# A post-norm attention and expert kernel: moving one store, one load and one rounding

## The chip, the cores and the metric

The kernel runs on one core of a Trainium2 chip. The metric is the device time of one execution in microseconds (us), the median over several executions. Five engines run their own lists of instructions side by side and wait for each other by semaphores: TensorE (PE in the profile, with its weight loads as PEld), VectorE (DVE), ScalarE (ACT), GpSimd (POOL) and SyncE (SP). In this kernel SP issues every DMA, in the order in which its list has them. An instruction that waits holds back everything behind it on its own engine.

## The reference

The input is x of shape (8, 512, 256): 8 batches of 512 rows. One layer is computed, in float32:

```
q   = (x @ wq_a + b) @ wq_b + b            # 16 heads, 128 plain + 64 rotary columns each
ckv = x @ wkv_a + b                        # 64 latent columns + 64 rotary key columns
k, v = heads of (ckv[:64] @ wkv_b + b)     # 16 heads, 128 + 128 columns
s   = (q . k) / sqrt(128); p = softmax(s)  # per head, 512 x 512
x1  = layernorm(x + concat(p @ v) @ wo + b)
out = layernorm(x1 + experts(x1))          # 2 shared units, 6 of 8 routed units, hidden width 128
```

## The kernel before

The work has two stages. The first makes attention and the first layer norm for all batches and leaves x1 in DRAM; the second, the experts, reads it back. The change touches the first stage alone.

**Steps.** Heads are taken in pairs, 8 pairs in a batch, 64 in all. `walk` (line 271) calls a function `step` once for each pair on each compute engine; here "step 3" of a batch is the one that makes the scores of pair 3. The work on one pair is spread over six steps. A step makes the scores of its own pair (S), prepares the query of the next pair (Q), finishes the transposes of the pair before (R, one step back), multiplies the probabilities of the pair two steps back with the values (T), scales the result of three steps back (U), projects that of four steps back (O), and, where that pair was the batch's last, does the residual, the statistics and the layer norm (O and N, which fall into steps 3 and 4 of the next batch). Steps 6 and 7 also make the latents, keys and values of the next batch.

**Inside a step** there are four blocks k = 0 to 3 (two per head). PE makes the scores of a block in three rounded products (lines 503 to 505: high by high, high by low, low by high). DVE takes the row maximum (983), ACT the exponentials (763), DVE transposes them in 32 x 32 squares (935). Between the blocks PE runs the products of the next query (437), the projection (480 to 482) and the products with the values (467).

**The next query.** Each pair's query has two parts, one for each head. For the first, DVE takes the product from its bank and turns it (926, `query_first`), POOL adds the rotated half (1209), ACT rounds the sum to the high part q_hi (727, `query_high(Q, 0)`), and POOL subtracts it to get the low part q_lo (1204). The second goes by ACT's `query_evac` (723), two POOL operations (1213, 1215), ACT's `query_high(Q, 1)` and POOL again. PE's scores of the next step wait for the first q_lo at block 0. In ACT's list `query_evac` stands ahead of the exponentials of block 2, and `query_high(Q, 0)` behind them:

```
for k in range(BLOCKS):
    if k == 2 and Q is not None:
        query_evac(Q)
    ...                                # the two exponentials of block k
    if k == 2:
        ...
        if Q is not None:
            query_high(Q, 0)
```

**Regrouping.** After the transposes a pair's probabilities lie in squares that have to change partitions. `regroup` (319) does it by DMA: it waits for the pair's inverse sums (`inv_turned`, 321), writes them to DRAM (322), waits for the last transpose, issues 16 copies of 128 KB inside the SBUF (328) and two loads that spread the inverse sums (335). The regrouping of pair p is issued in step p+1, and PE reads the result in step p+2, between blocks 1 and 2 (`values_of`, 457, wait on `pt_set`).

**SP's order around the change.** SP starts with the weights and regroups pairs 0 to 3 of batch 0. Its loop over b then issues, in this order: the load of the next batch's transposed rows `x_t` (350); the regroupings of pairs 4 to 7 of batch b; those of pairs 0 to 3 of batch b+1; a wait for the residual and the load of the rows for the next residual, `x_b` (356); and `x1_out` (342 to 344), which waits until POOL has finished the layer norm of batch b (`x1_set`) and stores it. The layer norm is POOL's last work in step 4 of batch b+1 (`normalise_rows`, 1185 to 1188). Behind the loop SP goes on with pairs 4 to 7 of the last batch and with the loads of the second stage. The buffer `x_t` is free once the latents of a batch are made (`proj[1]`, in step 6).

Of the kernel before, what the change touches and what calls it, by code (L numbers as in the profile page):

```python
# [29 lines left out]
BATCH, SEQ, DIM = 8, 512, 256  # L30
HEADS, NOPE, ROPE, VHD = 16, 128, 64, 128
RANK = 64
PAIRS = HEADS // 2
# [14 lines left out]
def program(nc, t, out):  # L48
    ctx = ExitStack()
    with ctx:  # L50
        def sb(name, shape, dt=F32):
            return ctx.enter_context(nc.sbuf_tensor(name, shape, dt))

        def sem(name):
            return ctx.enter_context(nc.semaphore(name))

        def sems(name, n):
            return [sem(f"{name}{i}") for i in range(n)]
# [38 lines left out]
        x_t = sb("x_t", [P, DC, SEQ])  # L97
# [81 lines left out]
        xt_loaded, x_loaded = sem("xt_loaded"), sem("x_loaded")  # L179
        proj, v_turned = sems("proj", 2), sem("v_turned")  # L180
# [121 lines left out]
        def _(sp):  # L302
# [16 lines left out]
            def regroup(S):  # L319

                sp.wait_ge(inv_turned, S.n2)
                sp.dma_start(inv_dram[S.buf], inv_t[:]).then_inc(inv_stored, 16)
                sp.wait_ge(turned[3], S.n2)
                sp.wait_ge(pv, S.n2)
                sp.wait_ge(u_raw_set, S.n2)
                for pi in range(4):
                    for g in range(4):
                        sp.dma_start(probs_t[32 * g:32 * g + 32, S.buf, pi * 1024:(pi + 1) * 1024],  # L328
                                     turn_b[32 * pi:32 * pi + 32, S.buf, g * 1024:(g + 1) * 1024])\
                            .then_inc(pt_set[S.buf], 16)  # L330

                sp.wait_ge(inv_stored, S.count("stored", S.b * 128 + 16 * S.pair + 16))
                for h in range(2):
                    rows = inv_dram[S.buf].rearrange("(i c) q -> i (c q)", i=4)[:, h * P:h * P + P]
                    sp.dma_start(inv_b[64 * h:64 * h + 64, S.buf].rearrange("p (i c) -> p i c", i=4),
                                 rows.rearrange("(a i) c -> a i c", a=1).to_broadcast([64, 4, P]))\
                        .then_inc(inv_loaded[S.buf], 16)

            for p in range(4):
                regroup(Item(sp, 0, p))  # L340

            def x1_out(b, made):
                sp.wait_ge(x1_set, made)
                sp.dma_start(x1_dram[b], z[:].rearrange("p t d -> p (t d)")).then_inc(x1_stored, 16)

            with sp.Fori(0, BATCH - 1) as b:

                nb, made = sp.snap(b + 1), sp.snap(b + 2)
                sp.wait_ge(proj[1], nb)
                sp.dma_start(x_t[:], t["xT"][:, :, bass.ds(nb * SEQ, SEQ)]).then_inc(xt_loaded, 16)  # L350
                for p in range(4, PAIRS):
                    regroup(Item(sp, b, p))
                for p in range(4):
                    regroup(Item(sp, nb, p))
                sp.wait_ge(z_set, made)
                sp.dma_start(x_b[:], t["x"][nb]).then_inc(x_loaded, 16)
                x1_out(b, made)
            last = BATCH - 1

            sp.wait_ge(proj[1], BATCH)  # L360
            sp.wait_ge(x1_stored, 32)
            sp.dma_start(y_tok.rearrange("p t d -> p (t d)"), x1_dram[0]).then_inc(y_loaded, 16)
            for p in range(4, PAIRS - 1):
                regroup(Item(sp, last, p))

            sp.wait_ge(pt_set[0], 1024 * BATCH)
            sp.dma_start(raw_sh, t["w_sh"]).then_inc(fw_loaded, 16)
# [334 lines left out]
        def _(act):  # L702
            act.wait_ge(m_made, 1)
            act.wait_ge(q_loaded, 16 * 2)
            for k in range(2):
                m4 = bank[k][:].rearrange("p (a s j) -> p a s j", s=2, j=64)
                act.copy(wq_raw[:, 4 * k:4 * k + 4, 0, 64:128], m4[:, :, 0, :])
                last = act.copy(wq_raw[:, 4 * k:4 * k + 4, 1, 0:64], m4[:, :, 1, :])
# [5 lines left out]
            def query_latents(L):  # L714
                act.wait_ge(proj[0], L.b1)
                act.activation(lat[RANK:P], q_bank[0:RANK], ACT.Identity, bias=b_a[0:RANK, 0:1]).then_inc(cq_raw_set, 1)
                act.wait_ge(cq_raw_set, L.b1)
                act.copy(cq[RANK:P], lat[RANK:P]).then_inc(cq_hi_set, 1)

            def query_evac(Q):  # L720
                act.wait_ge(qproj[1], Q.n1)
                act.wait_ge(q_lo_set[1], Q.n1)
                act.activation(roped[:, 1], q_bank[:], ACT.Identity, bias=b_q[:, Q.pair, 1:2]).then_inc(q_evac[1], 1)

            def query_high(Q, h):
                act.wait_ge(q_added[h], Q.n2 if h else Q.n1)
                act.copy(q_hi[:, Q.buf, h], roped[:, h]).then_inc(q_hi_set[h], 1)  # L727

            def key_high(V, h):
                act.wait_ge(k_full, V.b1)  # L730
                if h == 0:
                    act.activation(k_hi[:, 0], k_rope[:], ACT.Identity, scale=SCALE).then_inc(k_hi_set[0], 1)
                else:
                    act.activation(k_hi[0:RANK, 1], k_rope[ROPE:P], ACT.Identity, scale=SCALE)
                    act.activation(k_hi[RANK:P, 1], k_rope[0:ROPE], ACT.Identity, scale=SCALE).then_inc(k_hi_set[1], 1)

            def values_in(T):
                act.wait_ge(v_next_set, T.b1)
                act.wait_ge(pv, T.after(3))
                act.copy(v_lat[:], v_next[:]).then_inc(v_set, 1)  # L740

            def u_high(U):
                act.wait_ge(u_raw_set, U.after(4))
                act.wait_ge(o_done, U.n1)
                act.copy(u_hi[:, U.buf], u_raw[:]).then_inc(u_hi_set, 1)  # L745

            def g_high(r):
                act.wait_ge(g_made, r + 1)
                act.copy(g_hi[:, 4 * r:4 * r + 4, :], z_bank[:].rearrange("p k (a n) -> p (k a) n", a=2))\
                   .then_inc(g_hi_set, 1)  # L750

            def step(S, Q, R, T, U, O, N, latents=None, values=None):
                if T is not None and T.pair == 0:
                    values_in(T)
                for k in range(BLOCKS):
                    if k == 2 and Q is not None:
                        query_evac(Q)
                    act.wait_ge(rowmax[k], S.n1)

                    act.wait_ge(turned[(k + 2) % BLOCKS], S.n1)  # L760
                    for m in range(2):
                        j = 2 * k + m
                        e = act.activation(probs[:, k % 2, m * SEQ:(m + 1) * SEQ], s_bank[k % 2][:, m], ACT.Exp,  # L763
                                           bias=neg_max[:, S.buf, j:j + 1], accum_out=sums[:, S.buf, j:j + 1])
                    e.then_inc(exp_done[k], 1)
                    if k == 0:
                        if U is not None:
                            u_high(U)
                    if k == 1 and values is not None:

                        act.wait_ge(scores[1], S.n1)
                        key_high(values, 0)
                    if k == 2:
                        if O is None and S.pair < 2:
                            g_high(S.pair)
                        if Q is not None:
                            query_high(Q, 0)
                        if latents is not None:
                            query_latents(latents)
                        if values is not None:  # L780

                            act.wait_ge(scores[3], S.n1)
                            key_high(values, 1)
                    if k == 3:
                        if Q is not None:
                            query_high(Q, 1)
# [8 lines left out]
            key_high(first, 1)  # L795

            items = walk(act, step)

            u_high(items[5])
# [537 lines left out]
```

## Time and profile before

| | |
|---|---|
| median of 3 runs | 1351.28 us (1350.61 to 1352.27) |
| the profiled execution | 1353.33 us |
| its span from the first to the last instruction | 1351.5 us |
| PE busy | 1209.0 us, 89% |
| DVE, ACT, POOL busy | 77%, 52%, 51% |
| mean granted TensorE clock | 0.967 |
| copies of the regroupings | 1024 of 128 KB |

The profile cuts the span into 40 slices. The first 30 or so are the first stage, some 122 us to a batch; the rest is the second stage. The granted clock is given as a share of full speed: 1.00 is 2.4 GHz, 0.5 is 1.2 GHz. An idle time is named with what ended it: "<-POOL q_lo L1204" means that the instruction started when line 1204 on POOL had written q_lo.

### The profile page before, as it was taken

The page shows a single profiled execution, that of the slowest core. Times are in us where ns is not written, and L with a number is a line of the kernel's source. Part 1 is how long each engine was busy: PE and PEld are TensorE (multiplying, and loading weights), DVE is VectorE, ACT ScalarE, POOL GpSimd, SP SyncE. Part 2 cuts the span into 40 slices and gives each one's busy share as a digit, 9 for nine tenths or more (in the row PEclk, how much of TensorE's full clock was granted, in tenths as well). Part 3 has the DMA queues.
Part 4 walks back from the last instruction along what each step waited for, and adds up shares of the span by engine and source line. Part 5 has one row for each costly group of instructions (what it writes and reads, how often), then busy time and mean ns, then how long its engine had stood idle before and what let it go on. Part 6 is the DMA issues. An engine that isn't in the chain of part 4 may idle for free.

```text
span 1351.5 us, 18873 instructions
## 1 busy us (share of the span) xinstructions
PE 1209.0 (89%) x5680; PEld 790.8 (59%) x5680; DVE 1038.7 (77%) x1382; ACT 699.2 (52%) x1582; POOL 691.5 (51%) x510
## 2 busy tenths in 40 slices
PE   6889999899899989998998999899874999999996
PEld 4545555455455545554554555455442888888885
DVE  2688989799788969887896989698855466766764
ACT  2456555465556545654554555465534445445442
POOL 1355566555655555574555566555623244444354
PEclk8899999999999989998999999899997999999998
DMA  6277677677757776776777576677784011001100
GB/s 246 47 165 187 143 178 176 167 171 171 192 137 182 168 189 138 179 180 153 166 167 202 137 177 172 160 170 177 190 207 146 16 48 47 30 32 47 47 32 32
DMA packets 107405, 188.15 MB, mean 139 GB/s; under 512 B 29800, under 2 KB 67056, under 8 KB 106736
## 3 DMA queue, kind: packets, MB, share of 16 engines
q1 hardware_dynamic: 107376, 187.80, 56.4%
q8 instruction: 14, 0.23, 0.1%
q14 instruction: 15, 0.12, 0.0%
HBM read 44.06 MB, written 9.44 MB: 40 GB/s over the span
## 4 chain that ended last, share of the span: by engine, by line
PE 32%; DVE 23%; issue 17%; POOL 11%; SPq 10%; ACT 4%; DMA 3%; DVEq 0%; POOLq 0%; ACTq 0%
SPq L328 8%; DVE arena L935 8%; DVE neg_max L983 4%; PE s_bank L605 3%; PE s_bank L607 3%; PE s_bank L606 3%; POOL q_lo L1204 3%; POOL roped L1209 3%; PE u_bank L467 3%; PE s_bank L503 2%; DVE roped L926 2%; DMA arena<-arena 2%; DVE rot L920 2%; PE s_bank L504 2%; PE s_bank L505 2%
## 5 line engine op out<-in xcount | busy, mean ns | idle before, releaser
L763 ACT ACTIVATE arena<-s_bank,neg_max 128x512 f32<-128x512 f32 x512 | 347.4, 684 | 249.3 <-DVE neg_max L983 248.3
L983 DVE TENSOR_REDUCE neg_max<-s_bank 128x2 f32<-128x1024 f32 x256 | 308.7, 1206 | 105.5 <-PE s_bank L505 103.7
L935 DVE STREAM_TRANSPOSE arena<-arena 128x1024 f32<-128x1024 f32 x256 | 315.5, 1232 | 16.8 <-DMA arena<-arena 16.6
L1204 POOL TENSOR_TENSOR q_lo<-roped,q_hi 128x512 fp32r<-128x512 f32 x128 | 166.5, 1300 | 284.3 <-ACT q_hi L727 284.3
L467 PE MATMUL u_bank<-arena,v_lat 128*64 128x512 f32 x1024 | 267.8, 624 | 38.4 <-DMA arena<-arena 38.3
L503 PE MATMUL s_bank<-k_hi,q_hi 128*128 128x512 f32 x512 | 231.0, 451 | 33.5 <-POOL q_lo L1204 32.6
L503 PEld LDWEIGHTS s_bank<-k_hi,q_hi 128*128 128x128 f32 x512 | 98.3, 192 | 196.2 <-issue 113.0
L505 PE MATMUL s_bank<-k_hi,q_lo 128*128 128x512 f32 x512 | 205.6, 401 | 0.0
L504 PE MATMUL s_bank<-k_lo,q_hi 128*128 128x512 f32 x512 | 205.3, 401 | 0.0
L1243 POOL TENSOR_TENSOR u_lo<-arena,u_hi 128x512 fp32r<-128x512 f32 x64 | 89.8, 1403 | 166.3 <-ACT u_hi L828 165.4
L437 PE MATMUL q_bank<-cq,wq_split 128*128 128x512 f32 x384 | 128.9, 417 | 22.8 <-DVE v_next L914 10.9
L467 PEld LDWEIGHTS u_bank<-arena,v_lat 128*64 128x64 f32 x1024 | 57.5, 137 | 147.3 <-issue 99.4
L727 ACT CAST q_hi<-roped 128x512 fp32r<-128x512 f32 x128 | 79.0, 617 | 122.5 <-POOL roped L1215 117.4
L1209 POOL TENSOR_TENSOR roped<-roped,rot 64x512 f32<-64x512 f32 x64 | 81.7, 1277 | 102.3 <-DVE roped L926 102.3
L1199 POOL TENSOR_TENSOR u_lo<-u_raw,u_hi 128x512 fp32r<-128x512 f32 x64 | 81.6, 1275 | 76.9 <-ACT u_hi L745 76.9
L505 PEld LDWEIGHTS s_bank<-k_hi,q_lo 128*128 128x128 f32 x512 | 98.7, 193 | 23.3
L504 PEld LDWEIGHTS s_bank<-k_lo,q_hi 128*128 128x128 f32 x512 | 99.1, 194 | 17.9 <-issue 3.3
L1141 DVE SCALAR_TENSOR_TENSOR arena<-arena 128x512 f32<-128x512 f32 x64 | 53.4, 836 | 71.4 <-ACT arena L841 60.2
L763 ACT ACTIVATION_READ_ACCUMULATOR arena<-s_bank,neg_max 128x1 f32 x512 | 100.1, 196 | 0.0
L437 PEld LDWEIGHTS q_bank<-cq,wq_split 128*128 128x128 f32 x384 | 65.9, 194 | 52.3 <-DVE rot L920 17.0
L838 ACT ACTIVATE arena<-s_bank,b_pre 128x512 f32<-128x512 f32 x64 | 44.1, 689 | 93.6 <-PE s_bank L607 93.3
L1215 POOL TENSOR_TENSOR roped<-roped,rot 64x512 f32<-64x512 f32 x64 | 86.5, 1351 | 5.0
(147 smaller groups left out, 2151.9 us busy)
## 6 DMA issues: line engine op xcount, KB each, us to landing
arena<-arena SPq DMA_DIRECT2D x1024, 128.0 KB, 2.3
inv_b<-inv_scratch SPq DMA_DIRECT2D x128, 128.0 KB, 3.4
x_t<-in_xT SPq DMA_DIRECT2D x8, 512.0 KB, 4.6
x_b<-in_x SPq DMA_DIRECT2D x8, 512.0 KB, 4.5
x_scratch<-z SPq DMA_DIRECT2D x8, 512.0 KB, 2.7
x_t<-x_scratch SPq DMA_DIRECT2D x8, 512.0 KB, 3.8
x_b<-x_scratch SPq DMA_DIRECT2D x8, 512.0 KB, 3.3
out<-z SPq DMA_DIRECT2D x8, 512.0 KB, 3.2
```

Source lines behind the costliest of these rows:

```text
L328: sp.dma_start(probs_t[32 * g:32 * g + 32, S.buf, pi * 1024:(pi + 1) * 1024], turn_b[32 * pi:32 * pi + 32, S.buf, g * 1024:(g + 1) * 1024])\
L437: mm = pe.matmul(q_bank[:], wq_split[:, Q.pair, s, c * P:(c + 1) * P], cq[:], start=(s == 0), stop=(s == 1))
L467: mm = pe.matmul(u_bank[64 * h:64 * h + 64, :], v_lat[:, kt], rhs, start=(kt == 0), stop=(kt == TT - 1))
L503: pe.matmul(dst, q_hi[:, S.buf, h, cols], k_hi[:, h], start=True, stop=False)
L504: pe.matmul(dst, q_hi[:, S.buf, h, cols], k_lo[:, h], start=False, stop=False)
L505: mm = pe.matmul(dst, q_lo[:, S.buf, h, cols], k_hi[:, h], start=False, stop=True)
L763: e = act.activation(probs[:, k % 2, m * SEQ:(m + 1) * SEQ], s_bank[k % 2][:, m], ACT.Exp, bias=neg_max[:, S.buf, j:j + 1], accum_out=sums ...
L935: dve.transpose(rows[:, k // 2, 8 * (k % 2):8 * (k % 2) + 8], probs[:, k % 2].rearrange("p (a g c) -> p a g c", a=8, g=4)).then_inc(turned ...
L983: dve.tensor_reduce(neg_max[:, S.buf, 2 * k:2 * k + 2], s_bank[k % 2][:], AX.X, ALU.max, negate=True).then_inc(rowmax[k], 1)
L1204: pool.tensor_tensor(q_lo[:, Q.buf, h], roped[:, h], q_hi[:, Q.buf, h].bitcast(F32), ALU.subtract)\
L1209: pool.tensor_tensor(roped[0:ROPE, 0], roped[0:ROPE, 0], rot[0:ROPE], ALU.add).then_inc(q_added[0], 1)
L1243: pool.tensor_tensor(h_lo[:, SLOT[u]], hidden[:, u % 2], h_hi[:, SLOT[u]].bitcast(F32), ALU.subtract)\
```

## The change

Three things move; no operation is added or taken away.

1. The store of the layer norm (`x1_out`) is issued behind the regrouping of pair 5 of the following batch, no longer ahead of that of pair 4.
2. The load of the next batch's `x_t` is issued behind the regrouping of pair 0, no longer ahead of that of pair 4. The load of `x_b` stays where it was, behind pair 3 (so it now is the last thing ahead of pair 4). SP's loop runs from pair 6 of a batch to pair 5 of the next, six times, and its seventh turn is written out behind it without an `x_t` load. In the last batch the second stage's first load (`y_tok`, into the buffer of `x_t`) comes behind pair 5 instead of ahead of pair 4.
3. ACT issues `query_high(Q, 0)` directly behind `query_evac`, ahead of the exponentials of block 2.

```diff
+            def rows_in(b, made):
+                sp.wait_ge(proj[1], made)
+                sp.dma_start(x_t[:], t["xT"][:, :, bass.ds(b * SEQ, SEQ)]).then_inc(xt_loaded, 16)
+
+            regroup(Item(sp, 0, 0))
+            rows_in(1, 1)
-            for p in range(4):
+            for p in range(1, 6):
                 regroup(Item(sp, 0, p))
 ...
-            with sp.Fori(0, BATCH - 1) as b:
-
-                nb, made = sp.snap(b + 1), sp.snap(b + 2)
-                sp.wait_ge(proj[1], nb)
-                sp.dma_start(x_t[:], t["xT"][:, :, bass.ds(nb * SEQ, SEQ)]).then_inc(xt_loaded, 16)
-                for p in range(4, PAIRS):
+            def batch(b, nb, made, more):
+
+                for p in range(6, PAIRS):
                     regroup(Item(sp, b, p))
-                for p in range(4):
+                regroup(Item(sp, nb, 0))
+                if more:
+                    rows_in(made, made)
+                for p in range(1, 4):
                     regroup(Item(sp, nb, p))
                 sp.wait_ge(z_set, made)
                 sp.dma_start(x_b[:], t["x"][nb]).then_inc(x_loaded, 16)
+                for p in range(4, 6):
+                    regroup(Item(sp, nb, p))
                 x1_out(b, made)
+
+            with sp.Fori(0, BATCH - 2) as b:
+                batch(b, sp.snap(b + 1), sp.snap(b + 2), True)
+            batch(BATCH - 2, BATCH - 1, BATCH, False)
             last = BATCH - 1
 ...
-            for p in range(4, PAIRS - 1):
-                regroup(Item(sp, last, p))
+            regroup(Item(sp, last, PAIRS - 2))
 ...
                     if k == 2 and Q is not None:
                         query_evac(Q)
+                        query_high(Q, 0)
 ...
-                        if Q is not None:
-                            query_high(Q, 0)
```

## Rows read from the trace of the kernel before

**Rows 1.** Waits, longest first: engine, line, waited for, total us, times, longest.

```profile
PE u_bank L467 <- DMA arena<-arena: 38.3, 14, 4.9
PE s_bank L503 <- POOL q_lo L1204: 32.6, 46, 2.4
```

**Rows 2.** Stretches: bounds, us, busy us (instructions) per engine, PEclk, DMA share, GB/s.

```profile
169.21:899.37 730.16, 665.36 (x2857) 384.28 (x2857) 622.79 (x733) 405.22 (x997) 417.71 (x312) 0.98 0.72 169
534.58:547.92 13.34, 12.96 (x58) 7.63 (x58) 11.54 (x14) 7.99 (x21) 7.70 (x6) 1.00 0.78 175
561.26:589.85 28.59, 26.36 (x116) 15.25 (x117) 26.74 (x37) 16.23 (x41) 15.37 (x12) 1.00 0.73 167
589.85:603.90 14.05, 12.90 (x58) 7.69 (x59) 11.63 (x14) 8.42 (x22) 12.37 (x9) 1.00 0.67 186
603.90:656.68 52.78, 46.07 (x186) 26.16 (x187) 41.99 (x47) 26.51 (x64) 26.48 (x19) 0.94 0.69 160
122.86:169.21 46.35, 43.70 (x187) 24.80 (x187) 42.20 (x48) 27.43 (x68) 26.82 (x19) 1.00 0.68 157
954.52:1004.55 50.03, 41.46 (x189) 25.24 (x189) 35.80 (x42) 23.96 (x61) 28.78 (x21) 0.97 0.78 193
```

**Rows 3.** Timeline of SP, batch 4: start us, us, engine, line, operation, what, count.

```profile
540.54 0.33 SPq L322 DMA_DIRECT2D inv_scratch<-inv_t  x1
540.99 10.10 SPq L328 DMA_DIRECT2D arena<-arena  x16
551.22 1.30 SPq L335 DMA_DIRECT2D inv_b<-inv_scratch  x2
...
594.59 0.38 SPq L356 DMA_DIRECT2D x_b<-in_x  x1
599.53 0.36 SPq L344 DMA_DIRECT2D x_scratch<-z  x1
600.52 0.63 SPq L350 DMA_DIRECT2D x_t<-in_xT  x1
```

**Rows 4.** Timeline of DVE: the inverse sums of pair 4, batch 4, turned.

```profile
595.45 0.21 DVE L943 STREAM_TRANSPOSE inv_t<-inv 128x32 f32<-128x32 f32 x1
```

**Rows 5.** Timeline of PE, batches 0 and 4; in brackets idle us before, what ended it.

```profile
128.83 0.65 PE L467 MATMUL u_bank<-arena,v_lat 128*64 128x512 f32 x2 [0.58 <-DMA arena<-arena]
...
547.92 0.50 PE L503 MATMUL s_bank<-k_hi,q_hi 128*128 128x512 f32 x1 [0.39 <-POOL q_lo L1204]
...
553.25 0.65 PE L467 MATMUL u_bank<-arena,v_lat 128*64 128x512 f32 x2
...
575.62 0.50 PE L503 MATMUL s_bank<-k_hi,q_hi 128*128 128x512 f32 x1 [1.44 <-POOL q_lo L1204]
...
589.85 0.49 PE L503 MATMUL s_bank<-k_hi,q_hi 128*128 128x512 f32 x1 [0.48 <-POOL q_lo L1204]
...
603.90 0.50 PE L503 MATMUL s_bank<-k_hi,q_hi 128*128 128x512 f32 x1 [1.15 <-POOL q_lo L1204]
...
614.19 1.12 PE L467 MATMUL u_bank<-arena,v_lat 128*64 128x512 f32 x2 [4.92 <-DMA arena<-arena]
```

**Rows 6.** Page, part 6: DMA issues, count, KB each, us to landing.

```profile
arena<-arena SPq DMA_DIRECT2D x1024, 128.0 KB, 2.3
```

**Rows 7.** Timelines of ACT and POOL, steps 1 and 5 of batch 4.

```profile
544.57 0.69 ACT L763 ACTIVATE arena<-s_bank,neg_max 128x512 f32<-128x512 f32 x1 [0.79 <-DVE neg_max L983]
...
545.91 0.61 ACT L727 CAST q_hi<-roped 128x512 fp32r<-128x512 f32 x1
...
546.60 1.27 POOL L1204 TENSOR_TENSOR q_lo<-roped,q_hi 128x512 fp32r<-128x512 f32 x1 [2.97 <-ACT q_hi L727]
...
600.58 1.27 POOL L1209 TENSOR_TENSOR roped<-roped,rot 64x512 f32<-64x512 f32 x1
```

**Rows 8.** Lines 976 and 908: duration ns min/median/max, first and last start us.

```profile
L976 DVE TENSOR_SCALAR var_e<-mv x8: 170/1019/1024, 212.0 to 1036.4; 128x4 f32<-128x4 f32 x8
...
L908 DVE SCALAR_TENSOR_TENSOR k_lo<-k_rope,k_hi x24: 648/1291/1692, 29.8 to 885.8; 64x512 fp32r<-64x512 f32 x16, 128x512 fp32r<-128x512 f32 x8
```

## The prediction

> **What bounds the kernel now.** I read the waits first [rows 1]. PE, the busiest engine, loses 38.3 us to the regrouping copies in 14 waits, the longest 4.9, and 32.6 us to q_lo in 46 waits of at most 2.4. Next come stretches cut at the first scores of a step [rows 2]. Six batches take 730.16 us, so 121.69 each. A plain step (step 1) takes 13.34, step 2 the same; steps 3 and 4 together 28.59, step 5 14.05; what is left for steps 6, 7 and 0 is 121.69 - 2 x 13.34 - 28.59 - 14.05 = 52.37. Batch 0 does the same three steps in 46.35. The granted clock is the second difference: 0.94 in the long stretch, 1.00 in batch 0's.
>
> SP's timeline shows the cause [rows 3]. The inverse sums of pair 4 are turned at 595.66 [rows 4], but SP has stood since 594.97 waiting for the layer norm; its store goes out at 599.53, the load of `x_t` at 600.52, and pair 4 only at 601.15. PE stands 4.92 us for the copies and runs on at 614.19 [rows 5], then partly at 1.2 GHz.
>
> In the plain steps two things end almost together. PE waits 0.39 for q_lo [rows 5]. The copies are hardly earlier than needed: sixteen from 540.99 take SP 10.10 [rows 3], so the last goes out at 550.5 and lands 2.3 later [rows 6], at 552.8; PE reads at 553.25 [rows 5]. The slack is 0.45.
>
> **The change, part by part.** The sum is made against the profiled execution, 1353.33 us (span 1351.5 and 1.8 around it); the median of the runs is 2.05 lower.
>
> *Store and load off the place ahead of pair 4.* Pair 4 then starts with its inverse sums, some 5.5 us earlier. Batch 0 is the nearest row for what remains: there no store waits, the `x_t` load alone lies ahead of pair 4, and PE waits 0.58 [rows 5]. In the changed kernel `x_b`, as large, lies there. So I take batch 0's stretch whole, 0.58 included: 52.37 - 46.35 = 6.02 per batch. The bounds are 6.6 (no wait) and, if the load costs what the whole stall costs now, 0. Where the moved DMAs go: the store now follows pair 5, whose successor is issued a long step later; layer norm is finished by then, so the wait is none. The `x_t` load goes between pairs 0 and 1. SP holds a regrouping for 552.52 - 540.54 = 11.98 [rows 3], and with 0.63 for the load it needs 12.6 to 12.8 of a step that falls to about 12.95: it fits by 0.2. Its bytes lie ahead of pair 1's copies, and PE may wait the same 0.6 in step 3; but there DVE is the bound (below), so I price it at nothing. If DVE gave no cover it would be 0.6 per batch, 4 us. The `x_b` issue, 0.38, ends with about 0.2 to spare before pair 4 is due.
>
> *q_hi earlier.* ACT idles 0.79 before the exponentials at 544.57, so `query_evac` ended at 543.78; q_hi ran at 545.91 [rows 7]. It takes 0.61, which fits into that idle time, so in plain steps the exponentials start as before. q_lo comes 2.1 earlier, and each q_lo wait of PE in rows 5 (0.39 to 1.44) is shorter than that. What is late next differs:
> - Starts of steps 1, 2 and 3, 0.39 each: the next to be late are the copies, with 0.45. I take 0.35 each, 1.05 per batch (bounds 0 and 1.17).
> - Start of step 4, 1.44: nothing. DVE is busy 26.74 of the 28.59 us of steps 3 and 4 [rows 2]; it also has the residual and the statistics, and scores that come earlier only wait for it.
> - Start of step 5, 0.48: gained whole, since q_lo alone ends that wait.
> - Start of step 6, 1.15: in step 5 POOL comes to the first query behind the layer norm, at 600.58, and ends at 601.85 [rows 7]. ACT now stands until then ahead of the exponentials of block 2. q_hi (0.61) and two exponentials (0.69 each, less overlap) end at 603.8, and PE's next scores, which need them too, started at 603.90 [rows 5]: the wait costs nothing even if POOL comes no earlier. It will come earlier, as its list starts from an earlier q_lo in step 4. I take 1.0 (bounds 0 and 1.15).
>
> *POOL's operations beside other DVE operations.* Line 976, on DVE's full stretch of steps 3 and 4, takes 1.02 in seven of eight cases and 0.17 in the last, at 1036.4, when POOL has nothing to do; line 908 takes 0.65, 1.29 and 1.69 [rows 8]. The long ones end with a POOL operation of the second query part. With the first q_lo 2.1 us earlier, that operation is over before 976 starts: 0.85 per batch. For 908 some of the long cases fall away (three in a batch, excess up to 1.04 each), but the first, now free, comes beside the earlier q_lo; I take 0.4 (bounds -0.6 and 1.7). The Trainium skill, page "SBUF — State Buffer", section "Who interferes with whom", has the rule: VectorE with two SBUF inputs and GpSimd share one port pair under an exclusive lock, and the later one waits for the whole operation. The durations fit that [rows 8]; the rule also speaks against the change, since other operations now collide, and that is the second rival.
>
> *Sums.* A middle batch: 6.02 + 1.05 + 0.48 + 1.0 + 0.85 + 0.4 = 9.8; six of them 58.8.
> Batch 7: two plain gaps 0.7, step 5's start 0.48, line 976 0.85, together 2.0. From its step 5 on, 50.03 us pass until PE reads pair 6 [rows 2]. Now: step 5 13.05 (14.05 - 1.0), step 6 13.4 (12.95, and 0.45 for the copies behind `x_b`), so step 7 starts at 26.45. SP is then the bound: pair 5 is issued 5.95 into step 6, at 19.0, holds SP to 31.0; store, `y_tok` load and their waits take 1.05; pair 6 goes out at 32.05 and lands 12.3 later, plus 0.4 for the bytes ahead: 44.8. Gain 5.2; with 2.0 that is 7.2.
> Batch 0: 0.58 + 0.35 + 0.4 in steps 6 to 0, less up to 0.8 for `x_t` ahead of its pair 1: 0.5.
> Together 66.5. 1353.33 - 66.5 = 1286.8, and 2.05 lower as a median: **1285 us**. The second stage is untouched.
>
> **Rivals.**
> 1. *The copies are the floor everywhere.* The slack is 0.45, any delay of the copies eats it, and the earlier q_hi brings nothing. For it: the slack is as small as the gap it should free. Against: SP's issue is steady, 10.10 for sixteen. Of each batch 1.05 + 0.48 + 1.0 + 0.85 + 0.4 = 3.8 is lost, seven times 26: 1311. That the rounding does not do what it says is the same case.
> 2. *The lock moves.* In steps 6 and 7 DVE forms latents, keys and their low parts with two SBUF inputs, and these now meet POOL's earlier operations. Three more collisions at up to 1.04 [rows 8] on DVE's chain, seven times: 22 us, 1307. For it: DVE is the bound from the key to the next query. Against: today's collisions there fall away at the same time.
> 3. *Slower: the stall is copied.* The regrouping copies queue behind 512 KB in two places of each batch, ahead of pair 1 and ahead of pair 4, and each stops PE and drops its clock as the store does now, 6.02. Fourteen times that is 84: 1369. It is slower than before from 66.5 / 14 = 4.75 a place. Against: batch 0's 0.58 behind the same size. The Trainium skill, page "DMA: Bandwidth & Descriptors", section "Queues, rings and completion order", says that each DMA engine consumes descriptors in ring order, so the copies do stand behind the whole load; batch 0's row shows how little of it PE sees.
>
> **How the numbers follow.** The forecast has 0.71, the first rival 0.12, the second 0.13, the third 0.02; 0.02 is left for more than forecast. The forecast's own range is 1275 to 1298: the bounds of the wait behind `x_b` (4 up or down), the plain gaps (7 and 1), 908 (7 and 9), step 6's start (7 and 1), not all at once. For 8 in 10 I reach towards the first two rivals: 1273 to 1308. A measurement of this kernel tells about 0.2%, 2.7 us, from no change. Faster by more 0.96, within 0.02, slower 0.02.
>
> **What would show it.** In the profile after: PE's wait for the copies falls from 38.3 to under 10, with none over 1.5, and PE's wait for q_lo from 32.6 to under 6; the granted clock is 1.00 through steps 6, 7 and 0, which take about 45.5; SP's store no longer has pair 4 behind it; line 976 has a median near 0.17. The sum is wrong where a plain step stays at 13.3 with PE waiting for the copies (first rival), where 908, 894 (`cq`) or 901 (`k_rope`) are long and steps 7 and 0 grow (second), or where PE waits over 4 us behind `x_t` or `x_b` (third). A batch should take about 111.9.

## The result, and the profile after

The changed kernel takes 1287.15 us (median of 4 runs, 1285.22 to 1287.87); the kernel before took 1350.94 us beside it (1349.93 to 1352.27). The ratio is 0.9516, its 95% interval 0.9493 to 0.9540. The forecast was 1285 us, with a range of 1273 to 1308.

| | before | after |
|---|---|---|
| the profiled execution, us | 1353.33 | 1287.63 |
| its span, us | 1351.5 | 1285.8 |
| PE busy, us and share | 1209.0, 89% | 1194.9, 93% |
| mean granted TensorE clock | 0.967 | 0.976 |
| six batches, stretch between first scores of step 1 | 730.16 | 671.32 |

The first view is the page: busy time of the engines, and the chain that ended last, by engine.

```profile
PE 1194.9 (93%) x5680; PEld 788.5 (61%) x5680; DVE 1022.6 (80%) x1382; ACT 700.0 (54%) x1582; POOL 692.5 (54%) x510
...
PE 49%; DVE 19%; SPq 13%; issue 8%; DMA 5%; ACT 4%; POOL 1%; DVEq 0%; POOLq 0%; ACTq 0%
```

PE's busy time fell by 14 us although it does the same 5680 products: they ran more of their time at the higher clock (0.976 on the mean, 0.967 before). POOL's share of the chain is 1% (11% before), and SP's queue rose from 10% to 13%. So POOL's low parts no longer hold the end, and SP's issue of copies does so more.

The second view is the waits, in the same columns as [rows 1], and of the page's part 5 the line of the scores that wait for q_lo (idle time before the group, and the part of it that q_lo ended, stand last).

```profile
PE u_bank L478 <- DMA arena<-arena: 26.8, 20, 5.3
...
L514 PE MATMUL s_bank<-k_hi,q_hi 128*128 128x512 f32 x512 | 228.3, 446 | 4.3 <-POOL q_lo L1214 2.4
```

PE's wait for q_lo is gone: 32.6 us became 2.4. Its wait for the copies is not: 38.3 became 26.8, in 20 places where it was 14. That is the first sign that a term of the forecast did not hold.

The third view is the stretches, cut as in [rows 2] (columns as there), in the order: six batches; a plain step; steps 3 and 4; step 5; steps 6, 7 and 0 of batch 4; the same three of batch 0; from step 5 of batch 7 until PE reads pair 6.

```profile
165.44:836.76 671.32, 651.05 (x2858) 381.13 (x2857) 609.60 (x733) 406.08 (x997) 418.33 (x313) 0.99 0.78 184
504.18:517.15 12.97, 12.95 (x61) 7.70 (x59) 11.57 (x14) 8.12 (x21) 7.72 (x7) 1.00 0.80 184
530.02:557.21 27.19, 26.30 (x119) 15.23 (x117) 25.81 (x37) 16.13 (x41) 15.41 (x13) 1.00 0.78 180
557.21:570.16 12.95, 12.90 (x60) 7.71 (x58) 11.56 (x14) 8.12 (x21) 11.27 (x9) 1.00 0.86 208
570.16:614.86 44.70, 43.19 (x188) 24.90 (x186) 41.00 (x48) 26.93 (x66) 27.62 (x21) 1.00 0.75 176
121.76:165.44 43.68, 43.09 (x189) 24.79 (x187) 40.91 (x48) 27.03 (x66) 26.50 (x20) 1.00 0.70 160
889.79:938.14 48.35, 39.92 (x191) 24.26 (x189) 36.25 (x42) 24.64 (x63) 27.25 (x20) 0.99 0.86 207
```

The plain step is now 12.95 of PE's work in 12.97, and step 5 is 12.90 in 12.95: nothing is left to gain there without taking work from PE. Six batches gained 730.16 - 671.32 = 58.84. What remains of the 65.7 between the two profiled executions lies in front of them (they begin at 165.44 and no longer at 169.21, 3.77) and behind them (449.0 to the end of the span, 452.1 before, 3.1).

The fourth view is SP's timeline in batch 4 (columns as in [rows 3]), then the two places where PE reads pair 4 behind its load of `x_b`, in batches 1 and 4.

```profile
562.43 0.45 SPq L362 DMA_DIRECT2D x_b<-in_x  x1
563.07 0.33 SPq L322 DMA_DIRECT2D inv_scratch<-inv_t  x1
563.50 10.35 SPq L328 DMA_DIRECT2D arena<-arena  x16
...
588.23 0.45 SPq L350 DMA_DIRECT2D x_scratch<-z  x1
```

```profile
239.93 1.11 PE L478 MATMUL u_bank<-arena,v_lat 128*64 128x512 f32 x4 [2.41 <-DMA arena<-arena]
...
576.76 1.08 PE L478 MATMUL u_bank<-arena,v_lat 128*64 128x512 f32 x4 [1.19 <-DMA arena<-arena]
```

SP is out of the way in time: `x_b` goes out, and pair 4 follows within 0.7 us, where the store and its wait used to stand [rows 3]. The store (line 350) now goes out behind pair 5. Yet PE stands for pair 4 in every batch, by 2.41, 2.13, 1.68, 1.19, 1.06, 1.39 and 1.05 us in batches 1 to 7. In batch 4 the last of the sixteen copies was issued at 573.26 and landed 3.5 later, where the median landing is 2.3; PE went on at 576.76.

The fifth view is ACT around block 2 of a plain step, as in [rows 7].

```profile
513.37 0.61 ACT L738 CAST q_hi<-roped 128x512 fp32r<-128x512 f32 x1
514.16 0.69 ACT L775 ACTIVATE arena<-s_bank,neg_max 128x512 f32<-128x512 f32 x1 [0.18 <-DVE neg_max L993]
```

The rounding takes 0.61 of the 0.79 that ACT idled there [rows 7], and 0.18 of idle time is left: the exponentials still start when DVE's maximum is ready.

The last view is the busy time of four lines of DVE (busy us, mean ns of one, and idle time before), of the kernel before and of the changed one; it stands for the question of the locks [rows 8].

```profile
L908 DVE SCALAR_TENSOR_TENSOR k_lo<-k_rope,k_hi 64x512 fp32r<-64x512 f32 (+1 forms) x24 | 28.1, 1171 | 7.9 <-ACT k_hi L735 4.5 <-ACT k_hi L732 3.1
L894 DVE TENSOR_TENSOR cq<-lat,cq 64x512 fp32r<-64x512 f32 x8 | 10.7, 1343 | 4.3 <-ACT cq L718 4.3
L976 DVE TENSOR_SCALAR var_e<-mv 128x4 f32<-128x4 f32 x8 | 7.3, 911 | 0.3
L901 DVE TENSOR_TENSOR k_rope<-k_rope,lat 64x512 f32<-64x512 f32 x8 | 7.1, 890 | 0.3
```

```profile
L918 DVE SCALAR_TENSOR_TENSOR k_lo<-k_rope,k_hi 64x512 fp32r<-64x512 f32 (+1 forms) x24 | 19.8, 825 | 7.9 <-ACT k_hi L746 4.5 <-ACT k_hi L743 3.1
L904 DVE TENSOR_TENSOR cq<-lat,cq 64x512 fp32r<-64x512 f32 x8 | 11.8, 1478 | 4.3 <-ACT cq L729 4.3
L986 DVE TENSOR_SCALAR var_e<-mv 128x4 f32<-128x4 f32 x8 | 1.4, 170 | 0.3
L911 DVE TENSOR_TENSOR k_rope<-k_rope,lat 64x512 f32<-64x512 f32 x8 | 5.5, 684 | 0.3
```

The statistics line fell from 0.91 to 0.17 each, the low parts of the keys from 28.1 us to 19.8 in all, `k_rope` lost its long case, and `cq` takes a little longer. Per batch that is 0.74 for the statistics and (8.3 + 1.6 - 1.1) / 8 = 1.1 for the rest.

### The profile page after: what moved, and what is told of

Read it like the earlier page. It is cut to its first block, busy times and chain, and to the rows that moved or that the text cites. A ratio compares the mean times of both kernels' runs of the same rounds, so it can differ in the third digit from the quotient of the medians.

```text
span 1285.8 us, 18841 instructions
## 1 busy us (share of the span) xinstructions
PE 1194.9 (93%) x5680; PEld 788.5 (61%) x5680; DVE 1022.6 (80%) x1382; ACT 700.0 (54%) x1582; POOL 692.5 (54%) x510
## 4 chain that ended last, share of the span: by engine, by line
PE 49%; DVE 19%; SPq 13%; issue 8%; DMA 5%; ACT 4%; POOL 1%; DVEq 0%; POOLq 0%; ACTq 0%
SPq L328 12%; PE u_bank L478 9%; DVE arena L945 7%; PE s_bank L514 5%; DVE neg_max L993 4%; PE s_bank L516 4%; PE s_bank L515 4%; PE q_bank L448 4%; PE s_bank L616 4%; DMA arena<-arena 4%; PE s_bank L618 4%; PE s_bank L617 4%; PE z_bank L633 1%; PE z_bank L635 1%; PE z_bank L634 1%
## 5 line engine op out<-in xcount | busy, mean ns | idle before, releaser
L478 PE MATMUL u_bank<-arena,v_lat 128*64 128x512 f32 x1024 | 264.7, 618 | 27.2 <-DMA arena<-arena 26.8
L1214 POOL TENSOR_TENSOR q_lo<-roped,q_hi 128x512 fp32r<-128x512 f32 x128 | 171.0, 1336 | 161.3 <-ACT q_hi L738 161.3
L514 PE MATMUL s_bank<-k_hi,q_hi 128*128 128x512 f32 x512 | 228.3, 446 | 4.3 <-POOL q_lo L1214 2.4
L1219 POOL TENSOR_TENSOR roped<-roped,rot 64x512 f32<-64x512 f32 x64 | 82.1, 1283 | 115.5 <-DVE roped L936 115.5
L1223 POOL TENSOR_TENSOR roped<-roped,rope 64x512 f32<-64x512 f32 x64 | 83.8, 1309 | 9.2
```

The lines of the kernel that those rows point to most:

```text
L478: mm = pe.matmul(u_bank[64 * h:64 * h + 64, :], v_lat[:, kt], rhs, start=(kt == 0), stop=(kt == TT - 1))
L514: pe.matmul(dst, q_hi[:, S.buf, h, cols], k_hi[:, h], start=True, stop=False)
L1214: pool.tensor_tensor(q_lo[:, Q.buf, h], roped[:, h], q_hi[:, Q.buf, h].bitcast(F32), ALU.subtract)\
L1223: pool.tensor_tensor(roped[RANK:P, 1], roped[RANK:P, 1], rope[RANK:P, 1], ALU.mult).then_inc(q_cos, 1)
```

## The experiments

Two theories stood at the start. The first is the forecast's: three causes that add up (a store in SP's way, a late low part, locks), each removed at its own place, and a small wait behind `x_b`. The rival: the bytes of a load ahead of a regrouping, not the time that SP loses, set when the copies land, and with the earlier rounding nothing hides them any more. The lengths of steps below are means over batches 1 to 6, cut at the first scores of each step as above.

**1. SP's new order alone** (`sp_only`). The changed kernel with the rounding where it was:

```diff
                     if k == 2 and Q is not None:
                         query_evac(Q)
-                        query_high(Q, 0)
 ...
                     if k == 2:
 ...
+                        if Q is not None:
+                            query_high(Q, 0)
```

> The changed order on SP with the old place of the rounding. Sum theory: each batch loses again what the earlier rounding gave, 3.8 us by the prediction's terms (1311) and 4.8 by the lengths in the trace of after (1321). So 1311 to 1321, with line 976 back at 1.02, the q_lo waits back at 0.39 to 1.44, and steps 6, 7 and 0 near batch 0's 46.35. Floor theory (the copies bound every step, the rounding brings nothing): 1287 to 1290.

Measured: 1312.34 us, ratio 0.9703 (0.9682 to 0.9725). Its six batches and its waits:

```profile
166.88:859.05 692.17, 653.30 (x2856) 377.30 (x2857) 622.36 (x733) 405.71 (x997) 419.03 (x312) 1.00 0.76 179
```

```profile
PE s_bank L514 <- POOL q_lo L1215: 31.4, 50, 2.4
...
PE u_bank L478 <- DMA arena<-arena: 9.3, 10, 4.0
```

A batch takes 692.17 / 6 = 115.36, 6.33 less than before, against the 6.02 that the forecast had for it; every step but 6 and 7 stays as it was. The striking row is the last one: with `x_b` in the same place as in the changed kernel, PE waits 9.3 us in all for the copies, not 26.8, and step 6 takes 16.2, not 18.24. The bytes are the same. Two things differ. PE starts step 6 about 1.05 later, held 1.15 by q_lo. And the copies of pair 4 land earlier: the last of them 18.6 us behind the first scores of step 5 (20.6 in batch 3), and not 19.3 to 21.1. SP's timeline shows `x_b` and the copies of pair 4 in batches 4 and 3 of this run, and PE's read of pair 4 in batch 3:

```profile
573.18 0.45 SPq L362 DMA_DIRECT2D x_b<-in_x  x1
...
574.77 10.52 SPq L328 DMA_DIRECT2D arena<-arena  x16
...
458.65 0.45 SPq L362 DMA_DIRECT2D x_b<-in_x  x1
...
459.68 10.21 SPq L328 DMA_DIRECT2D arena<-arena  x16
```

```profile
473.31 1.08 PE L478 MATMUL u_bank<-arena,v_lat 128*64 128x512 f32 x4 [1.21 <-DMA arena<-arena]
```

In batch 4 the load has 574.77 - 573.18 = 1.59 before the first copy, and the last copy lands 2.4 behind its issue; in the changed kernel it has 563.50 - 562.43 = 1.07, and the last copy takes 3.5. In batch 3 SP is late, its copies start 0.8 later in the step, the load has 1.03, the last copy takes 4.0, and PE waits 1.21 although it comes to pair 4 as late as in the other batches. So the later start of PE hides only a part. Worked out from these times, it alone would leave some 0.6 of the changed kernel's mean wait of 1.64, and the earlier landing alone some 0.3. These two are estimates; no run separates the two causes.

**2. The early rounding alone** (`round_only`). The kernel before with the one line moved:

```diff
                     if k == 2 and Q is not None:
                         query_evac(Q)
+                        query_high(Q, 0)
 ...
-                        if Q is not None:
-                            query_high(Q, 0)
```

> The old order on SP with the new place of the rounding. Sum theory: the stall ahead of pair 4 stays, about 6 us in each of seven batches, and the rounding gives its 3.8 to 4.8: 1317 to 1325. A second reading: POOL reaches the layer norm earlier too (its list starts from an earlier q_lo), the store goes out up to 1.7 us sooner and the stall shrinks by as much: down to 1306. Floor theory: 1351.

Measured: 1312.99 us, ratio 0.9711 (0.9687 to 0.9735). The stretches (six batches; steps 6, 7 and 0 of batch 4) and SP's timeline around pair 4 of another batch:

```profile
163.88:859.20 695.32, 660.39 (x2858) 384.29 (x2856) 609.82 (x733) 406.37 (x997) 418.07 (x313) 0.98 0.75 178
576.72:626.82 50.10, 45.54 (x189) 26.04 (x187) 41.08 (x48) 26.94 (x66) 27.58 (x21) 0.93 0.70 161
```

```profile
685.14 0.38 SPq L356 DMA_DIRECT2D x_b<-in_x  x1
687.87 0.36 SPq L344 DMA_DIRECT2D x_scratch<-z  x1
```

A batch takes 115.89, 5.80 less than before, where the rounding's terms of the forecast make 3.78. By steps the 5.80 are 1.63 in step 0, 0.37 and 0.42 in steps 1 and 2, 1.38 in steps 3 and 4, 0.94 in step 5, 0.81 in step 6 and 0.25 in step 7. Two of these were priced too low: step 0 (the key lines on DVE, below) and step 6. In step 6 the stall itself is shorter, since POOL comes to the layer norm earlier: the store goes out 2.73 behind `x_b` here and 4.94 behind it before [rows 3]. That this is the cause was not tested by a run of its own.

Alone, the parts gain 6.33 + 5.80 = 12.13 a batch; together they gain 9.80. So 2.33 of a batch is lost where they meet.

**3. Only the store moved away from pair 4** (`store_only`). The changed kernel, with the load of `x_t` directly behind that of `x_b` (in batch 0 behind pair 3):

```diff
-                regroup(Item(sp, nb, 0))
-                if more:
-                    rows_in(made, made)
-                for p in range(1, 4):
+                for p in range(4):
                     regroup(Item(sp, nb, p))
                 sp.wait_ge(z_set, made)
                 sp.dma_start(x_b[:], t["x"][nb]).then_inc(x_loaded, 16)
+                if more:
+                    rows_in(made, made)
                 for p in range(4, 6):
```

> As the changed kernel, but the x_t load directly behind the x_b load, ahead of pair 4, instead of between pairs 0 and 1. If the copies' DMA engines are nearly full, a load ahead of them is a backlog that they carry to the last copy: 512 KB more, as much again as x_b's own 1.1 to 2.4 us in step 6, and a fallen clock in more batches: 1300 to 1315, with step 3 shorter or equal. If the rings have room and drain within the sixteen copies: 1288 to 1292.

Measured: 1310.15 us, ratio 0.9689 (0.9663 to 0.9715). Steps 6, 7 and 0 of batch 4, and PE at pair 4:

```profile
579.58:629.23 49.65, 45.63 (x188) 26.04 (x187) 41.12 (x48) 26.91 (x66) 27.57 (x21) 0.93 0.71 168
```

```profile
588.65 1.97 PE L478 MATMUL u_bank<-arena,v_lat 128*64 128x512 f32 x4 [3.66 <-DMA arena<-arena]
```

SP does not wait for the layer norm here but issues two loads, 1 MB, ahead of pair 4, whose regrouping starts 0.7 later for the second of them. PE waits 3.66, the granted clock of the stretch is 0.93 (0.94 with the stall), and a batch takes 115.73. Most of what the store's wait cost can be had from two loads alone, without any wait of SP.

**4. `x_b` behind pair 4** (`xb_behind4`):

```diff
+                regroup(Item(sp, nb, 4))
                 sp.wait_ge(z_set, made)
                 sp.dma_start(x_b[:], t["x"][nb]).then_inc(x_loaded, 16)
-                for p in range(4, 6):
-                    regroup(Item(sp, nb, p))
+                regroup(Item(sp, nb, 5))
```

> As the changed kernel, but the x_b load behind pair 4's regrouping instead of ahead of it. Backlog theory: the wait of 1.1 to 2.4 us in step 6 goes, pair 5 has over 4 us of slack for the load, step 6 is 16.0 in every batch, no clock falls there: 1271 to 1276. If the wait comes from the copies' own landing and not from the load: 1285 to 1288.

Measured: 1273.68 us, ratio 0.9413 (0.9390 to 0.9437). Stretches and waits:

```profile
163.71:821.11 657.40, 647.87 (x2859) 378.42 (x2857) 608.42 (x733) 406.44 (x997) 417.93 (x313) 1.00 0.80 188
558.99:602.41 43.42, 43.07 (x189) 24.77 (x187) 40.88 (x48) 27.00 (x66) 27.62 (x21) 1.00 0.77 187
```

```profile
PE u_bank L478 <- DMA arena<-arena: 13.8, 13, 3.4
```

A batch takes 109.57, 12.12 less than before: the sum of the two parts alone. Step 6 takes 16.00. The same load ahead of pair 5 costs nothing, because pair 5 is issued in step 6, which is three microseconds longer than the step 5 in which pair 4 is issued.

**5. Half of `x_b`** (`xb_half`), in the changed kernel's place:

```diff
-                sp.dma_start(x_b[:], t["x"][nb]).then_inc(x_loaded, 16)
+                sp.dma_start(x_b[:, 0:2], t["x"][nb, :, 0:2]).then_inc(x_loaded, 16)
```

> As the changed kernel, but only half of x_b is loaded (256 KB, two of its four row blocks); the other half keeps batch 0's rows, so the residual is left wrong in part. Backlog theory (bytes ahead of the copies are carried to the last copy): the lateness of pair 4, 1.2 to 2.9 us over the plain 12.3, halves; step 6 falls from a mean of 18.2 to about 16.9, no clock falls there: 1277 to 1281. If a load costs by being there (its issue and its own latency, whatever its size): 1285 to 1288.

Measured: 1273.68 us, ratio 0.9425 (0.9396 to 0.9455). Steps 6, 7 and 0 of batch 4:

```profile
559.65:603.25 43.60, 43.18 (x188) 24.91 (x187) 40.89 (x48) 27.01 (x66) 27.62 (x21) 1.00 0.75 177
```

This version leaves two of the four row blocks of `x_b` unloaded. The number of instructions and SP's order are those of the changed kernel; only the bytes are halved, and the stretch falls from 45.67 to 43.68 on the mean of six batches, 0.26 above what it is with `x_b` out of the way. So it is the bytes, and the cost is not in proportion to them (0.26 for half, 2.25 for the whole). The Trainium skill, page "DMA: Bandwidth & Descriptors", section "Queues, rings and completion order", says that each DMA engine takes its descriptors in ring order; by that rule a load issued ahead stands in front of every copy behind it, and the traces agree (in batch 4 PE waits 3.66 us behind 1 MB in experiment 3, 1.19 behind 512 KB in the changed kernel, 0.08 behind 256 KB here).

**6. The late rounding in step 3 alone** (`late_in_3`), to tell the lock on the statistics from the wait for q_lo at the start of step 4:

```diff
-                        query_high(Q, 0)
+                        if S.pair != 3:
+                            query_high(Q, 0)
 ...
+                        if Q is not None and S.pair == 3:
+                            query_high(Q, 0)
```

> As the changed kernel, but in step 3 of each batch the rounding of the first query stands behind the exponentials again. Lock theory: line 976 meets POOL's operation again, 1.02 instead of 0.17, on DVE's full stretch: steps 3 and 4 together 0.85 longer, about 28.1, and 1293 in all; the q_lo wait of 1.4 at the start of step 4 is back and costs nothing of its own. If that wait is what the rounding gained there: 28.7 and 1297. If neither is on the path: 27.3 and 1287.

Measured: 1291.18 us, ratio 0.9551 (0.9517 to 0.9585). Steps 3 and 4 of batch 4, and the statistics line (duration in ns, min/median/max):

```profile
529.31:557.38 28.07, 26.34 (x118) 15.24 (x116) 26.65 (x37) 16.22 (x41) 15.44 (x13) 1.00 0.77 176
```

```profile
L989 DVE TENSOR_SCALAR var_e<-mv x8: 170/1024/1039, 207.7 to 972.9; 128x4 f32<-128x4 f32 x8
```

The line is back at 1.02, DVE's busy time grows by 26.65 - 25.81 = 0.84, and the two steps by 28.07 - 27.19 = 0.88 (on the mean of six batches by 28.07 - 27.31 = 0.76). The wait for q_lo at the start of step 4, 1.44 before [rows 5], came back in part only, 0 to 0.94 in the six batches; the two steps take 28.03 in a batch without it and 28.04 in the one with 0.94, so it costs nothing of its own, as forecast. The Trainium skill, page "SBUF — State Buffer", section "Who interferes with whom", says that an operation of VectorE and one of GpSimd which need the shared port pair exclude each other for a whole instruction; by that rule a line of 0.17 can take 1.02, and the trace agrees, since shifting POOL's work in one step brings the 0.85 back.

**7. Both loads where SP pauses** (`loads_in_gap`). As experiment 4, and `x_t` behind the store, behind pair 5 (the first of them ahead of pair 0 of batch 0; `y_tok` in its place in the last turn):

```diff
-                regroup(Item(sp, nb, 0))
-                if more:
-                    rows_in(made, made)
-                for p in range(1, 4):
+                if more:
+                    rows_in(made, made)
+                else:
+                    ...                        # the load of y_tok
+                for p in range(6, PAIRS):
+                    regroup(Item(sp, b, p))
+                for p in range(4):
                     regroup(Item(sp, nb, p))
```

> x_b behind pair 4 as before, the x_t load in SP's pause behind pair 5 and the store (first of batch 0's pair 0), and y_tok in its place in the last turn, so that no load lies directly ahead of a regrouping that PE waits for. The wait behind x_t in step 3 (0.5 to 1.9) goes; DVE theory: that wait was hidden behind DVE, steps 3 and 4 stay at 27.2, and only pair 6 of the last batch (landing 17.3 after its sums, plain 12.3) and batch 0 gain: 1267 to 1272. If step 3's wait counted: another 3 to 4 less.

Measured: 1270.06 us, ratio 0.9391 (0.9366 to 0.9416). The stretch from step 5 of batch 7 until PE reads pair 6:

```profile
876.98:921.62 44.64, 41.43 (x190) 25.03 (x188) 36.18 (x42) 24.73 (x63) 27.23 (x20) 0.96 0.85 207
```

With no `x_t` ahead of pair 1, steps 3 and 4 take 27.18 on the mean, and with it 27.19 (experiment 4): the load costs nothing there, since DVE sets the length of these two steps. The batch stays at 109.59. The median is 3.6 us below that of experiment 4, and by the traces the last batch gives it: what lies behind the six batches takes 447.1, not 450.4, since the load of `y_tok` no longer stands ahead of pair 6 (the stretch above took 48.6 in experiment 4).

**8. The last store out of the tail too** (`gap_and_tail`). As experiment 7, with the store of batch 6 behind the last weight load:

```diff
                 regroup(Item(sp, nb, 5))
-                x1_out(b, made)
+                if more:
+                    x1_out(b, made)
 ...
             sp.dma_start(sel_raw, t["sel"]).then_inc(fw_late_loaded, 16)
 ...
+            x1_out(BATCH - 2, BATCH)
```

> As loads_in_gap, with the store of batch 6 issued behind the last weight load, so that pair 6 of the last batch has nothing ahead. It is issued 0.5 to 1 sooner and lands 1 to 3 sooner, and the weights behind it with it: 2 to 4 less than loads_in_gap, if the store ends before the last residual needs z; if the residual waits for it, no gain or a few us lost.

Measured: 1269.36 us, ratio 0.9386 (0.9359 to 0.9414). The same stretch as in experiment 7:

```profile
874.07:918.11 44.04, 39.94 (x190) 24.28 (x188) 36.16 (x42) 24.70 (x63) 27.22 (x20) 1.00 0.84 197
```

The stretch falls by another 0.6, and the median by 0.7, within the scatter of the runs: that the store matters in the tail is not settled. The six batches are as in experiment 4 (657.88 and 657.40). This is the fastest version, 1269.36 against 1287.15 of the changed kernel and 1352 of the one before.

## Why the prediction was near, step by step

The time came within 2.2 us of the forecast. That it came so near is partly luck: two terms of a middle batch were wrong by 1.7 and 1.6, in opposite directions, and so were two smaller sums, those of the first batch (3.3 too low) and of the last (4.1 too high).

**What held.** Six batches gained 58.84, with 58.8 forecast. The plain steps 1 and 2 gained 0.32 and 0.45 each on the mean (0.35 forecast); steps 3 and 4 gained 28.58 - 27.31 = 1.27 (0.48 + 0.85 = 1.33 forecast); step 5 gained 1.05 (1.0 forecast). `x_t` ahead of pair 1 costs nothing (experiment 7), the wait at the start of step 4 cost nothing (experiment 6), and the rounding fits into ACT's idle time. Of the rivals, the copies were no floor (12.97 and not 13.3 in a plain step), and the locks became cheaper on the whole, `cq` aside. The mechanism of the third was there, at one of its two places and at 2.25 a batch instead of 6.

**The wait behind `x_b`, sized too low.** This is the step that failed: "Batch 0 is the nearest row for what remains", and its 0.58 was taken over. Steps 6, 7 and 0 take 45.67 on the mean, and 43.42 with `x_b` behind pair 4, so the load costs 2.25 a batch, 13.5 in six. PE waits 1.05 to 2.41 behind it (most of the rest lies in batches 1 and 2, with the longest waits, where the clock fell).

The 0.58 of batch 0 was another kind of wait. SP's timeline of batch 0, kernel before:

```profile
115.10 0.62 SPq L350 DMA_DIRECT2D x_t<-in_xT  x1
...
116.47 10.55 SPq L328 DMA_DIRECT2D arena<-arena  x16
```

There PE was not held by q_lo at the start of step 6. The load had 116.47 - 115.10 = 1.37 before the first copy, and the last copy landed 2.4 behind its issue, as it does with no load ahead. PE waited because SP issued that copy 16.8 behind the first scores of step 5, 1.0 later than in experiment 4: half of it since the first copy went out late, half since the sixteen took longer to issue. The slack of 0.45 took a part of it. In the changed kernel the load has 1.07, and the last copy takes 3.1 to 4.7. The same change that was credited 1.0 for the start of step 6 and 0.48 for that of step 5 took away what would have hidden this: PE comes to pair 4 earlier, and `x_b` goes out 0.5 later in step 5. Experiment 1 shows the two together: with the old rounding the load at this place costs next to nothing, step 6 being 16.20 against 16.00. Why so small a difference in the start of the load moves the last copy by a microsecond and more was not tested.

The bounds, from no wait to the whole stall, held, but the range counted only 4 us up or down for this term, and it came 10 higher in six batches. The rows had a nearer value. Sixteen copies of 128 KB take SP 10.10 [rows 3], so 512 KB are worth a quarter of it, 2.5 us; less the slack of 0.45 that is 2.1 as an estimate, within what the batches show; for half of the load, where 0.26 was measured, and for the order of experiment 1 it is too high.

**The locks in steps 7 and 0, their gain sized too low.** The forecast gave 0.4 for line 908, with other collisions as a rival; the rows of DVE give 1.1 for keys and `cq` together, and step 0 alone got shorter by 1.63 (15.56 to 13.93, with the 0.35 for the start of step 1 in it), step 7 by 0.24. The waits of PE show what the forecast passed over (before, then after):

```profile
PE q_bank L437 <- DVE v_next L914: 10.9, 8, 3.4
...
PE q_bank L448 <- DVE v_next L924: 3.4, 1, 3.4
```

In step 0 DVE made `v_next`, the values of the next batch, behind two of the long low parts of the keys (1.30 and 1.69 at the end of batch 4, now 0.75 and 0.69), and PE waited about 1.1 for it, once in each of seven batches. Seven of the eight waits are gone here and in experiment 2, and all eight are there in experiment 1, which leaves the rounding in its old place. `cq` takes as long as before or longer (1.48 in the mean, 1.34 before), but `k_rope` and most of the low parts no longer meet POOL. The two errors meet in one number: by its terms the forecast had 45.0 for the three steps and 0.58 for the load, 45.6; the trace has 43.4 and 2.25, 45.67.

**Batch 0, too low.** 0.5 was forecast and 3.77 came. Of this 2.67 lie in its steps 6, 7 and 0, 46.35 to 43.68; the lock's gain was set at 0.4 here as well. The rest is 0.4 in its steps 1 to 5 and 0.7 ahead of them. The 0.8 taken off for `x_t` is neither borne out nor refuted: step 3 of batch 0 took 15.32 without the load, 15.05 with it, and 13.50 with it in experiment 4. The size of the whole is uncertain too: the changed kernel and that of experiment 4 issue the same up to step 1 of batch 1, and reach it at 165.44 and 163.71.

**The last batch, too high.** 7.2 was forecast, and what lies behind the six batches got shorter by 3.1. Steps 1 to 4 of batch 7 gave 2.1 (2.0 forecast). From step 5 of batch 7 until PE reads pair 6 the forecast had 44.8; it is 48.35 (50.03 before); behind that read 0.7 was lost. SP's timeline in the tail, and PE's read:

```profile
921.68 0.60 SPq L350 DMA_DIRECT2D x_scratch<-z  x1
922.38 0.38 SPq L374 DMA_DIRECT2D x_t<-x_scratch  x1
922.80 1.01 SPq L322 DMA_DIRECT2D inv_scratch<-inv_t  x1
923.92 10.31 SPq L328 DMA_DIRECT2D arena<-arena  x16
```

```profile
938.14 6.11 PE L478 MATMUL u_bank<-arena,v_lat 128*64 128x512 f32 x14 [5.33 <-DMA arena<-arena]
```

Pair 6 goes out 922.80 - 889.79 = 33.0 into the stretch (32.05 forecast), and PE reads 15.3 later, not 12.7. "0.4 for the bytes ahead" is the term that failed: a store and a load, 1 MB, stand ahead of these copies, and the last of them lands 4.5 behind its issue. This is the same error as with `x_b`, a second time. With the load of `y_tok` moved, the stretch takes 44.64 (experiment 7), and the last copy lands after 2.3.

**The signs named in advance.** That PE's wait for the copies falls under 10 us with none over 1.5 did not come true: 26.8, with 5.33 in the tail and up to 2.41 behind `x_b`. The others did (q_lo 2.4, the statistics at 0.17, a batch of 111.89 against 111.9), and the granted clock is 1.00 in steps 6, 7 and 0 of batch 4, though not of every batch (below).

**What stays open.** Why the wait behind the same 512 KB falls from 2.41 in batch 1 to 1.06 in batch 5. In batch 1 SP issued the load and the copies 0.3 to 0.4 later in the step, which is a part of it; from batch 2 to batch 6 it issued the load and the first copy at the same time in the step, within 0.05, and the last copy still took 4.2 in batch 2 and 3.4 in batch 5.

## What to carry to other kernels

A load that is issued ahead of copies on the same queue can cost far more than the time of its issue (here 2.25 us a batch against 0.45). Its bytes at the rate of these copies, less their slack, gave the size here for 512 KB directly ahead, and too much where the load was halved or had half a microsecond more before the copies. Put it ahead of the copies with the longest time until they are read (here those issued in the long step). When two changes remove waits at neighbouring places, ask of each small wait that is taken from a trace what made it, and what other wait stood in front of it: here the 0.58 came from copies that were issued late, the 2.25 from copies that landed late; the waits for the late low part gave the load time to pass, and the parts gained 12.13 alone and 9.80 together. And when a sum comes out near, compare its terms all the same: here the term that was 1.7 too low led to a version that is 1.4% faster.

## What the runs showed of the hardware beyond that

The granted clock did not fall behind every wait of PE. In the changed kernel, two stretches around the read of pair 4, of batches 1 and 4:

```profile
234.00:253.50 19.50, 17.09 (x64) 9.58 (x63) 14.51 (x16) 9.54 (x23) 7.68 (x6) 0.91 0.84 205
569.00:589.00 20.00, 18.81 (x78) 10.41 (x75) 16.56 (x18) 11.73 (x29) 10.83 (x9) 1.00 0.84 195
```

Behind the wait of 2.41 us the mean is 0.91, so part of the stretch ran at 1.2 GHz; behind the wait of 1.19 it stayed at 2.4 GHz throughout. A wait of PE can thus cost more than its own length: step 6 took 4.0 longer in batch 1 than with `x_b` behind pair 4 (20.00 and 16.00), and 1.3 longer in batch 4 (17.27). Batch 2, with 2.13 of waiting, went as batch 1 did (19.78); behind the 1.68 of batch 3 the clock stayed.

The loads and the store take longer than they did: in the page's part 6 the median landing of `x_t` rose from 4.6 to 5.2 us, of `x_b` from 4.5 to 6.0 and of the layer norm's store from 2.7 to 3.9, while that of the copies stayed at 2.3. No wait of PE in the first stage names one of these three; the waits behind them name the copies, and a median over 1024 copies does not show how late some of them land.
